# Second layer as three products of halves, three single rounds first, and a new order of setup, banks and TensorE's work

## The edit

- The rounds are [2], [3], [6], [7,8], [19,21], [23,25], [0,4], [5,12]: three single rounds first, two double rounds of 1,250 rows last, where before there were two single rounds first and one last.
- On the queues: ids_sb is issued by ScalarE instead of ahead of all else by SP; the part of the first table that ScalarE issues is one piece instead of half the table.
- VectorE zeroes pairs ahead of round 0; GpSimd sets bias rows and ones ahead of its gathers; the bias of layer 2 isn't split.
- VectorE instead of ScalarE copies the last fill. It waits for it ahead of w_dense and w_lo.
- Banks after the last round rotate from the one freed longest ago, without l2_out's.
- The second layer: w2_hi (a cast on ScalarE behind gram(0,3)) and w2_lo (a subtraction on VectorE behind turn(0)); h1t_hi (ScalarE's former copy, now a cast) and h1t_lo (a subtraction on VectorE in the step "h1t"); the bias as one fp32 product, then hi x hi and hi x lo, a wait for h1t_lo, and lo x hi: twelve fp32r products.
- Order: batches 3,2 and 3,3 ahead of l2(1), gram(3,3) ahead of l2(2). Warm-up transposes: 16 instead of 18.

```diff
 HP = 125
-ROUNDS = [[2], [3], [6, 7], [8, 19], [21, 23], [0, 4], [5, 12], [25]]
-NK = [8, 8, 8, 8, 8, 10, 10, 8]
+ROUNDS = [[2], [3], [6], [7, 8], [19, 21], [23, 25], [0, 4], [5, 12]]
+NK = [8, 8, 8, 8, 8, 8, 10, 10]
 NR = len(ROUNDS)
...
-WARM_UPS = 18
+WARM_UPS = 16
...
     out += batch(2, 3) + gram(1, 3) + [("l2", 0)] + gram(2, 0) + [("turn", 1)] + batch(3, 0) + gram(2, 1)
-    out += [("l1", 1)] + gram(2, 2) + [("h1t", 1)] + batch(3, 1) + gram(2, 3) + [("l2", 1)] + batch(3, 2)
-    out += [("turn", 2)] + batch(3, 3) + gram(3, 0) + [("l1", 2)] + gram(3, 1) + [("h1t", 2)] + gram(3, 2)
-    out += [("l2", 2)] + gram(3, 3) + [("turn", 3), ("l1", 3), ("h1t", 3), ("l2", 3)]
+    out += [("l1", 1)] + gram(2, 2) + [("h1t", 1)] + batch(3, 1) + batch(3, 2) + gram(2, 3) + batch(3, 3)
+    out += [("l2", 1), ("turn", 2)] + gram(3, 0) + [("l1", 2)] + gram(3, 1) + [("h1t", 2)] + gram(3, 2, 3)
+    out += [("l2", 2), ("turn", 3), ("l1", 3), ("h1t", 3), ("l2", 3)]
     return out
...
-BY_DVE = [s[0] == "batch" and i > FILL_OF["fill", NH - 1] for i, s in enumerate(FILLS)]
+BY_DVE = [i >= FILL_OF["fill", NH - 1] for i in range(len(FILLS))]
 L2_BANK = FBANKS - 1
-BANK_OF = [i % FBANKS if i <= FILL_OF["fill", NH - 1] else (i - FILL_OF["fill", NH - 1]) % (FBANKS - 1)
-           for i in range(len(FILLS))]
+LAST_HOT = FILL_OF["fill", NH - 1]
+FREED = [b for b in [(LAST_HOT + 1 + k) % FBANKS for k in range(FBANKS)] if b != L2_BANK]
+BANK_OF = [i % FBANKS if i <= LAST_HOT else FREED[(i - LAST_HOT - 1) % len(FREED)] for i in range(len(FILLS))]
...
-        h1t = sb("h1t", [P, 4, P], F32)
+        h1t_hi = sb("h1t_hi", [P, 4, P], F32R)
+        w2_hi = hot[:, 0, :, :].rearrange("p w (k n) -> p (w k) n", n=HID2)
+        w2_lo = hot[:, 1, :, :].rearrange("p w (k n) -> p (w k) n", n=HID2)
+        h1t_lo = hot[:, 2, 0, :].rearrange("p (k q) -> p k q", q=P)
...
                     src = tables[f].rearrange("(p k) d -> p (k d)", p=HP)
-                    first = NK[0] // 2 * D if r == 0 else 0
+                    first = PIECE * D if r == 0 else 0
                     for a, b in ((0, 112), (112, HP)):
                         sp.dma_start(tab_raw[a:b, slot, k, first:NK[r] * D], src[a:b, first:]) \
                             .then_inc(table_landed[slot], 16)
-            sp.dma_start(ids_sb[:], ins["ids"].rearrange("(q t) f -> q t f", t=TILES)).then_inc(ids_landed, 16)
             for r in range(NR):
...
                                     pattern=[[-1, P]], channel_multiplier=1).then_inc(ident_made, 1)
+            pool.wait_ge(ident_made, 1)
+            nc.gpsimd.memset(turned_hi[96:P, :, :, :].bitcast(F32), 1.0).then_inc(bias_rows_set, 1)
+            pool.wait_ge(bias_rows_set, 1)
+            nc.gpsimd.memset(turned_lo[96:P, :, :, :].bitcast(F32), 0.0).then_inc(bias_rows_set, 1)
+            nc.gpsimd.memset(ones[:], 1.0).then_inc(ones_set, 1)
+            pool.wait_ge(bias_rows_set, 2)
             pool.wait_ge(ids_landed, 16)
...
         def _(act):
-            half = NK[0] // 2 * D
             for a, b in ((0, 112), (112, HP)):
-                act.dma_start(tab_raw[a:b, 0, 0, 0:half],
-                              tables[ONEHOT[0]].rearrange("(p k) d -> p (k d)", p=HP)[a:b, 0:half]) \
-                    .then_inc(first_half_landed, 16)
+                act.dma_start(tab_raw[a:b, 0, 0, 0:PIECE * D],
+                              tables[ONEHOT[0]].rearrange("(p k) d -> p (k d)", p=HP)[a:b, 0:PIECE * D]) \
+                    .then_inc(first_piece_landed, 16)
+            act.dma_start(ids_sb[:], ins["ids"].rearrange("(q t) f -> q t f", t=TILES)).then_inc(ids_landed, 16)
             def split_piece(c):
                 r, i = PIECES[c]
                 if r == 0 and i == 0:
-                    act.wait_ge(first_half_landed, 32)
-                elif i == (NK[r] // PIECE // 2 if r == 0 else 0):
+                    act.wait_ge(first_piece_landed, 32)
+                elif i == (1 if r == 0 else 0):
                     act.wait_ge(table_landed[r % TSLOTS], TABLE_LANDS[r])
...
                     for k in range(len(ROUNDS[r])):
-                        copy_fill(FILL_OF["fill", FIRST_OF[r] + k])
+                        if not BY_DVE[FILL_OF["fill", FIRST_OF[r] + k]]:
+                            copy_fill(FILL_OF["fill", FIRST_OF[r] + k])
                     if piece(r, NK[r] // PIECE - 1) + PSLOTS < len(PIECES):
...
                         .then_inc(first_taken, 1)
+                    if i == UNITS - 1:
+                        act.wait_ge(w2_landed, 16)
+                        nc.scalar.copy(w2_hi, w2_raw[:]).then_inc(w2_hi_made, 1)
                 elif kind == "turn":
...
                         act.wait_ge(l2_made, t)
-                    nc.scalar.copy(h1t[:], turn_ps[:]).then_inc(h1t_copied, 1)
+                    nc.scalar.copy(h1t_hi[:], turn_ps[:]).then_inc(h1t_hi_made, 1)
...
             nc.vector.memset(vec[:, :, :, VECS:QUAD], 0.0).then_inc(pads_zeroed, 1)
+            nc.vector.memset(pairs[:], 0.0).then_inc(pairs_zeroed, 1)
             dve.wait_ge(row_ids_cast, 2)
...
-            nc.vector.memset(pairs[:], 0.0).then_inc(pairs_zeroed, 1)
-            nc.vector.memset(turned_hi[96:P, :, :, :].bitcast(F32), 1.0).then_inc(bias_rows_set, 1)
-            nc.vector.memset(turned_lo[96:P, :, :, :].bitcast(F32), 0.0).then_inc(bias_rows_set, 1)
-            nc.vector.memset(ones[:], 1.0).then_inc(ones_set, 1)
+            dve.wait_ge(fill_made, LAST_HOT + 1)
+            fill_copy(nc.vector.tensor_copy, FILLS[LAST_HOT], BANK_OF[LAST_HOT]).then_inc(fill_copied_dve, 1)
             dve.wait_ge(dense_w1_landed, 32)
             nc.vector.tensor_tensor(w1_dense[:], w1_dense[:], w1_second[:], ALU.add).then_inc(w1_summed, 1)
-            dve.wait_ge(ones_set, 1)
-            dve.wait_ge(b2_landed, 16)
-            nc.vector.tensor_copy(ones_r[:], ones[:]).then_inc(b2_split, 1)
-            nc.vector.tensor_copy(b2_hi[:], b2_sb[:]).then_inc(b2_split, 1)
-            dve.wait_ge(b2_split, 2)
-            nc.vector.tensor_tensor(b2_lo[:], b2_sb[:], b2_hi[:].bitcast(F32), ALU.subtract).then_inc(b2_split, 1)
             for k in range(THIRDS):
...
                         .then_inc(turned_lo_made, 1)
+                    if t == 0:
+                        dve.wait_ge(w2_hi_made, 1)
+                        nc.vector.tensor_tensor(w2_lo, w2_raw[:], w2_hi.bitcast(F32), ALU.subtract) \
+                            .then_inc(w2_lo_made, 1)
+                elif kind == "h1t":
+                    t = step[1]
+                    dve.wait_ge(h1t_hi_made, t + 1)
+                    if t >= 1:
+                        dve.wait_ge(l2_made, t)
+                    nc.vector.tensor_tensor(h1t_lo, turn_ps[:], h1t_hi[:].bitcast(F32), ALU.subtract) \
+                        .then_inc(h1t_lo_made, 1)
                 elif kind == "l2":
...
                     if t >= 1:
-                        pe.wait_ge(h1t_copied, t)
+                        pe.wait_ge(h1t_lo_made, t)
                     for k in range(THIRDS):
...
                     if t == 0:
-                        pe.wait_ge(b2_split, 3)
-                        pe.wait_ge(w2_landed, 16)
+                        pe.wait_ge(ones_set, 1)
+                        pe.wait_ge(b2_landed, 16)
+                        pe.wait_ge(w2_hi_made, 1)
+                        pe.wait_ge(w2_lo_made, 1)
                         wait_copied(pe, LAST_IN_L2)
                     else:
                         pe.wait_ge(y_made, t)
-                    nc.tensor.matmul(l2_out, ones_r[:], b2_hi[:], start=True, stop=False)
-                    nc.tensor.matmul(l2_out, ones_r[:], b2_lo[:], start=False, stop=False)
-                    pe.wait_ge(h1t_copied, t + 1)
+                    nc.tensor.matmul(l2_out, ones[:], b2_sb[:], start=True, stop=False)
+                    pe.wait_ge(h1t_hi_made, t + 1)
                     for k in range(4):
-                        last = nc.tensor.matmul(l2_out, h1t[:, k, :], w2_sb[:, k, :],
-                                                start=False, stop=(k == 3))
+                        nc.tensor.matmul(l2_out, h1t_hi[:, k, :], w2_hi[:, k, :], start=False, stop=False)
+                        nc.tensor.matmul(l2_out, h1t_hi[:, k, :], w2_lo[:, k, :], start=False, stop=False)
+                    pe.wait_ge(h1t_lo_made, t + 1)
+                    for k in range(4):
+                        last = nc.tensor.matmul(l2_out, h1t_lo[:, k, :], w2_hi[:, k, :], start=False,
+                                                stop=(k == 3))
                     last.then_inc(l2_made, 1)
```

15 lines of the change are left out of this document (7 added, 8 removed).

## The computation

```
e = stack([tbl_f[ids[:, f]] for f in 26 tables], axis=1)          # 512 x 26 x 128
all_vecs = concatenate([dense[:, None, :], e], axis=1)            # 512 x 27 x 128
interactions = einsum('bnd,bmd->bnm', all_vecs, all_vecs)         # upper triangle: 351
z = concatenate([dense, interact_flat, dense], axis=1)            # 512 x 607
h = maximum(z @ W_top1 + b_top1, 0.0)                             # 607 -> 512
h = maximum(h @ W_top2 + b_top2, 0.0)                             # 512 -> 256
y = h @ W_top3                                                    # 256 -> 1
```

## The kernel as it stood

| | |
|---|---|
| runs | 123.38, 124.81, 124.87 us; median 124.81 |
| profiled execution | 124.13 us, its span 122.3 us |
| mean granted TensorE clock | 0.958 of full speed |
| busy, share of the span | PE 86%, PEld 67%, DVE 67%, ACT 40%, POOL 47% |
| HBM read | 16.27 MB, 133 GB/s over the span |

### Its profile

How to read it: one execution, slowest core, us unless ns; L and a number is a source line. 1 busy time by engine, 2 the same in 40 slices (tenths; PEclk the granted TensorE clock), 3 DMA queues, 4 the chain that set the end, 5 groups by cost and what they waited for, 6 DMA issues and landing times.

```text
span 122.3 us, 3385 instructions
## 1 busy us (share of the span) xinstructions
PE 105.3 (86%) x1434; PEld 82.0 (67%) x1434; DVE 81.5 (67%) x156; ACT 48.9 (40%) x89; POOL 57.2 (47%) x60
## 2 busy tenths in 40 slices
PE   4778936999999999999999762999999986994972
PEld 4645515788888888888888452777886875773560
DVE  4599939969899999999996797550641363005101
ACT  3225216227959378269429450132220510221130
POOL 2488888788883887606774819760620000000000
PEclk9999995589999999999999999599999999999999
DMA  3999999999999999999920210221010000000000
GB/s 81 258 265 260 259 289 255 249 261 255 259 243 225 262 236 231 257 297 243 279 76 21 56 35 21 48 48 27 24 48 5 5 0 5 0 5 0 0 0 1
DMA packets 6956, 16.49 MB, mean 135 GB/s; under 512 B 1927, under 2 KB 2568, under 8 KB 6942
## 3 DMA queue, kind: packets, MB, share of 16 engines
q1 hardware_dynamic: 5124, 12.61, 41.2%
q0 software_dynamic: 1664, 3.41, 11.5%
q10 hardware_dynamic: 154, 0.26, 0.6%
HBM read 16.27 MB, written 0.00 MB: 133 GB/s over the span
## 4 chain that ended last, share of the span: by engine, by line
PE 69%; DMA 9%; DVE 7%; ACT 5%; SPq 4%; issue 3%; DVEq 0%
PE fill_ps L523 17%; PE fill_ps L525 17%; DMA tab_raw<-in_tbl 9%; PE gram_ps L558 9%; PE fill_ps L610 6%; PE fill_ps L544 5%; PE l_ps L581 3%; SPq L292 3%; PE l_ps L588 2%; PE l_ps L584 2%; PE l_ps L585 2%; PE turn_ps L596 2%; ACT vec L240 2%; DVE w_lo L458 2%; PE turn_ps L568 1%
## 5 line engine op out<-in xcount | busy, mean ns | idle before, releaser
L335 POOL DMA_INDIRECT gathered<-in_tbl,ids_sb x52 | 56.4, 1084 | 31.4 <-issue 12.2
L523 PE MATMUL fill_ps<-hot,tab_hi 125*128 125x512 f32 x112 | 46.7, 417 | 5.2 <-DVE tab_lo L439 5.2
L525 PE MATMUL fill_ps<-hot,tab_lo 125*128 125x512 f32 x112 | 45.3, 405 | 0.0
L436 DVE TENSOR_SCALAR hot<-ids_bc,row_id 125x1024 fp32r<-125x1024 int32 (+1 forms) x68 | 42.1, 660 | 3.4 <-PE fill_ps L525 1.9
L523 PEld LDWEIGHTS fill_ps<-hot,tab_hi 125*128 125x128 f32 x112 | 22.1, 197 | 13.2 <-issue 7.2
L358 ACT CAST tab_hi<-tab_raw 125x512 fp32r<-125x512 f32 (+1 forms) x34 | 18.7, 558 | 28.0 <-DMA tab_raw<-in_tbl 16.6
L525 PEld LDWEIGHTS fill_ps<-hot,tab_lo 125*128 125x128 f32 x112 | 22.1, 197 | 4.2
L439 DVE TENSOR_TENSOR tab_lo<-tab_raw,tab_hi 125x512 fp32r<-125x512 f32 (+1 forms) x34 | 20.0, 588 | 3.9 <-ACT tab_hi L358 3.7
L558 PE MATMUL gram_ps<-vec 128*32 128x27 f32 x1024 | 13.0, 200 | 4.1 <-DVE pairs L472 2.5
L558 PEld LDWEIGHTS gram_ps<-vec 128*32 128x32 f32 x1024 | 11.2, 115 | 7.8 <-issue 5.0
L472 DVE COPY_PREDICATED pairs<-second,gram_ps 128x104 f32<-128x104 int32 x16 | 4.2, 269 | 17.2 <-ACT pairs L397 17.2
(11 more groups left out here) (48 smaller groups left out, 66.7 us busy)
## 6 DMA issues: line engine op xcount, KB each, us to landing
tab_raw<-in_tbl SPq DMA_DIRECT2D x8, 448.0 KB
ids_bc<-in_ids_hot SPq DMA_DIRECT2D x5, 512.0 KB, 12.0
tab_raw<-in_tbl SPq DMA_DIRECT2D x4, 560.0 KB
gathered<-in_tbl,ids_sb POOLq DMA_INDIRECT x52, 7.5
ids_bc<-in_ids_hot SPq DMA_DIRECT2D x3, 256.0 KB, 5.7
w_raw<-in_w_pairs SPq DMA_DIRECT2D x3, 256.0 KB, 17.9
w_sb<-in_W_top SPq DMA_DIRECT2D x1, 512.0 KB, 15.6
tab_raw<-in_tbl SPq DMA_DIRECT2D x8, 52.0 KB
```

Of the source, the lines that this page charges most:

```text
L335: pool.indirect_dma_start(out=gathered[:, n % GSLOTS, j, :], out_offset=None, in_=tables[f], in_offset=bass.IndirectOffsetOnAxis(ap=ids_sb ...
L436: nc.vector.tensor_scalar(hot[0:HP, (PIECE * c + k) % HOTS, 0:n, :], ids_bc[0:HP, slot, 0:n, :], row_id[0:HP, j:j + 1], None, ALU.is_equal ...
L523: nc.tensor.matmul(into, tab_hi[0:HP, c % PSLOTS, f, k * D:(k + 1) * D], one_hot, start=first, stop=False)
L525: used = nc.tensor.matmul(into, tab_lo[0:HP, c % PSLOTS, f, k * D:(k + 1) * D], one_hot, start=False, stop=last)
```

## Timing with the edit

Run time went down by 5.6%.

The changed kernel takes 117.79 us (median of four runs, 116.94 to 119.11), the kernel before 124.84 beside it (123.38 to 124.92): ratio 0.944, 95% interval 0.931 to 0.957. Ratios and intervals here are of fast runs alone, which leaves out runs that are over 1.5% above the fastest of the same kernel. Forecast were 118.8 us and 116.2 to 121.8. The execution that was profiled is the longest of the four, 119.11 us around a span of 117.3, so its trace shows less than the median's gain.

The account below looks back on a forecast made before the run. Bounds: TensorE, VectorE and DMA together in the rounds, then the table stream, the change to Gram and TensorE's path with two holes. Terms -0.35 - 1.3 - 0.15 - 1.4 - 1.75 - 0.4 = -5.35 gave 118.8 us, range 116.2 to 121.8.

Parts of the forecast that it names:

- Rounds: Start to end of the rounds: the later of two chains ends them at 69.6 us, before 69.95; -0.35 us.
- the chain of the prediction: End of the rounds: last table at 58.3, then 10.8 us of preparation, VectorE and TensorE pieces, ending at 69.1.
- The middle chain: Middle of the rounds: round 3 lands at 22.9, TensorE idles 4.1 us, clock costs 2.9 us; rounds end at 69.6.
- From rounds to Gram: Rounds' end to gram(0,2): VectorE drops its setup but copies the last fill; 4.25 us instead of 5.55, -1.3 us.
- Second layer: Second-layer products as fp32r halves: -0.15 us for tile 0, -0.4 us for tile 3.
- Order: Last tiles reordered: gram(3,0) comes earlier, -1.4 us, and the hole ahead of turn(3) goes, -1.75 us.
- The clock at the change to Gram: Rival between rounds and Gram: the clock holds, 1.7 us comes back, 117.1 us; chance 0.25.
- Tables late by microseconds: Rival in the rounds: round 3 at 26.66, last pair at 63.3, 4.5 us later, 123.3 us; chance 0.03.
- Halves paying for weights: Rival in the second layer: products also pay their weight loads, 124.1 or 127.9 us; chance 0.07.
- reordering without effect: Rival ahead of turn(2): VectorE's longer list makes a new hole, 1.4 us back, 120.2 us; within a shared 0.17.

Follow-up runs that it names:

- c0: The changed kernel run again, word for word: 118.73 us, ratio 0.933 to the kernel before.
- e2: The changed kernel with the old list of rounds and their old sizes: 117.66 us, ratio 0.932 to the kernel before.
- e4: The changed kernel with VectorE's memsets behind the rounds again and ScalarE copying the last fill: 121.32 us.
- e6: The changed kernel with VectorE's w_dense and two of three w_lo ahead of its wait for the last fill: 120.01 us.
- c1: The changed kernel with tile 0's two first-layer dense passes moved ahead of gram(0,2): 117.66 us, ratio 0.942 to the kernel before.
- e5: The changed kernel with 15 idle TensorE transposes ahead of gram(0,2): 121.28 us.

## Afterwards

### Why the prediction was right, step by step

The time came out 1.0 us below the forecast, inside the range, and the end of TensorE's work moved by 114.94 - 119.97 = -5.03 us in the profiled execution for a sum of -5.35. That agreement is in part luck. The execution profiled is the longest of four; the median fell by 7.05 us, and in c0, where the clock held, TensorE's work ended 7.04 us sooner. And the terms shared it out otherwise: -1.6 in the rounds, -0.8 from there to turn(0), -2.6 behind it.

**Rounds**, -0.35 forecast, -1.60 measured: the term that was mis-sized, and e2 shows that the new list didn't earn it, since its rounds end as soon with the old one. The last table did set the end, with two errors that partly cancel: it landed at 56.8, not 58.3, within the scatter that the later runs showed, and 11.5 us followed instead of 10.8. What followed was not the chain of the prediction (four pieces of VectorE, one of TensorE) but 2.1 us until ScalarE's copy was done and then the forty products on TensorE, 9.4 us. That ScalarE's copies of round 6 would lie beside TensorE's pieces is wrong: TensorE waited for one of them. The middle chain, which I let decide, did not: TensorE had work until 21.7, not 20.1, round 3 came at 21.84, not 22.9, so the idle time was 1.62 and not 4.1 us, and the clock did not fall (2.9 us that I had charged). The stall did move one round back, but to half its length. (The 22 transposes of that sum are 2.4 us at 0.11, not 2.6.)

**From rounds to Gram**, -1.3: gram(0,2) started 4.24 us behind the rounds for 4.25 forecast. VectorE's copy shows 1.04 us instead of 0.75, but w_dense starts 0.90 behind the copy's start (68.40 to 69.30), near the 0.8 of the sum. The removal of the memsets is worth the 1.3 us where VectorE ends late, as with the old list (e2: 72.27 - 68.06 = 4.21 for 5.55 before). With the new one VectorE's last subtraction ends 3.4 us ahead of the rounds' end in e4, the memsets find room there, and gram(0,2) starts 3.13 us behind the rounds: the wait for the fill, put ahead of w_dense, costs the microsecond that e6 takes back. I had taken what comes behind as unchanged, and that was wrong: the stall for code took 0.62 us there, and the clock fell for 6.8 us, not 3.4. From gram(0,2) to turn(0) it took 5.2 us (77.75 - 72.60) against 4.6 before (80.14 - 75.51), so 0.8 of the 1.3 us came through.

**Second layer**, -0.15 and -0.4: tile 0 takes 2.23 us (85.96 to 88.19) for 2.2 forecast, the tail 1.70 (113.25 to 114.95) for 1.63. **Order**, -1.4 and -1.75 with 0.15 of the layer in each: 3.33 us measured twice, for 2.85 without the layer's share. Both together forecast 3.7; 39.83 - 35.97 = 3.86 at the full clock, which leaves 0.53 for the layer where the terms had 0.85; 2.64 in the first profile, where 1.2 us went to the lower clock behind turn(0).

**Rivals.** The clock at the change to Gram both holds and falls, in one kernel: of the fourteen traces it held in c0 and c1, and in e5 with the filler. Tables late by microseconds is refuted: round 3 came at 21.84 and not at 26.66, and the last table, with all its scatter, by 58.8 and not at 63.3. Halves paying for weights and reordering without effect are refuted. The rival that I did not see is TensorE's code: it is the next limit behind VectorE, and what makes a further gain in this stretch small.
